# Drive products that wait for h, scans behind the LSTM step, and sums of squares on VectorE in a two-layer Mamba, LSTM and expert kernel

## The diff under test

Three things change. The `drive` product of GpSimd for the next scan waits, in periods with an LSTM, until the h of its own slot is done. The scan, with the decays issued in the periods without expert layers, moves in every slot from the end to the place behind the LSTM step, ahead of layer1 and layer0. In the attentions of chunks 5, 6 and 7 GpSimd only squares, into two tiles of the `decay` ring in turn, and VectorE adds the squares up, three tiles behind the arguments.

```diff
--- before.py
+++ after.py
@@ -578,6 +578,8 @@
     past = lambda q: q * (q + 1) // 2
     FOLD = 19 + 3 * U0
 
+    SPLIT = 5
+
     def layer1_pe(q):
         pe = nc.tensor
         pe.wait_ge(h_done, (q + 1) * CH)
@@ -764,7 +766,16 @@
         yield
         dve.wait_ge(ab_done, q + 1)
         dve.wait_ge(m_step, q * 2 + 2)
+        def add_square(i):
+            if q >= SPLIT and 1 <= i <= q:
+                dve.wait_ge(sq_done, past(q) + i + 1)
+                dve.wait_ge(ws_done, past(q) + i)
+                nc.vector.tensor_tensor(at_s[:, 1, :], at_s[:, 1, :], decay[:, i % 2, :, :].rearrange("p b t -> p (b t)"), ALU.add)\
+                    .then_inc(ws_done, 1)
+
         for i in range(q + 3):
+            if i >= 4:
+                add_square(i - 3)
             if i <= q:
                 if i >= 2:
                     dve.wait_ge(q_done, past(q) + i - 1)
@@ -777,6 +788,7 @@
                                         causal[:, :].rearrange("p (o t) -> p o t", o=1).to_broadcast([P, B, CH]),
                                         ALU.mult).then_inc(wm_done, 1)
             yield
+        add_square(q)
         yield
         yield
         dve.wait_ge(ss_summed, q + 1)
@@ -870,13 +882,18 @@
                 pool.wait_ge(wm_done, q + 1)
                 weights = at_m[:, 0, :]
             square, total = at_s[:, 0, :], at_s[:, 1, :]
-            if i:
+            at_s2 = decay[:, 0:2, :, :].rearrange("p k b t -> p k (b t)")
+            if i and q < SPLIT:
                 pool.wait_ge(ws_done, past(q) + i)
+            elif i > 2:
+                pool.wait_ge(ws_done, past(q) + i - 1)
+            if q >= SPLIT and i:
+                square = at_s2[:, i % 2, :]
             nc.gpsimd.tensor_tensor(square if i else total, weights, weights, ALU.mult).then_inc(sq_done, 1)
             pool.wait_ge(sq_done, past(q) + i + 1)
-            if i:
+            if i and q < SPLIT:
                 nc.gpsimd.tensor_tensor(total, total, square, ALU.add).then_inc(ws_done, 1)
-            else:
+            elif i == 0:
                 pool.sem_inc(ws_done, 1)
             yield
         yield
@@ -1131,7 +1148,7 @@
         put_drive(u, 0)
         yield
 
-    def put_drive(u, k):
+    def put_drive(u, k, step=0):
         pool = nc.gpsimd
         n, s_, j = u * NS + k, k // NB, k % NB
         if k < NB:
@@ -1139,18 +1156,22 @@
         rows_ready(pool, u, s_)
         if n >= 2:
             pool.wait_ge(scan_done, n - 1)
+        if step:
+            pool.wait_ge(h_done, step)
         nc.gpsimd.tensor_tensor(flat(drive[:, n % 2, :, :]), du[:, j, :], rows[:, (u * S + s_) % ROWS, 0, :], ALU.mult).then_inc(driven, 1)
         pool.wait_ge(driven, n + 1)
         pool.wait_ge(kc_done, u + 1)
         first = drive[:, n % 2, :, 0:1].rearrange("p b o -> p (b o)")
         nc.gpsimd.tensor_tensor(first, first, kc[:, j, s_, :], ALU.add).then_inc(drive_done, 1)
 
+    step_now = {"h": 0}
+
     def mamba_scan_pool(u, early):
         pool = nc.gpsimd
         for k in range(NS):
             n, j = u * NS + k, k % NB
             if k + 1 < NS:
-                put_drive(u, k + 1)
+                put_drive(u, k + 1, step_now["h"])
             yield
             if not early:
                 pool.wait_ge(weighed_done, n + 1)
@@ -1489,14 +1510,25 @@
         while slot < total or (u < NCH and done["leave"] <= LEAVE) or (u + 1 < NCH and done["pre"] <= PRE) \
                 or (i == 0 and done["fold"] <= fold_slots):
             next(lstm, None)
+            step_now["h"] = i * CH + slot + 1 if i < NCH and slot < CH else 0
             o = (slot - att) % LAYER
             if u < NCH and layer1 and att - 1 <= slot < tail - 2:
                 for _ in range({22: 1, 0: 2, 1: 2, 2: 2, 3: 1}.get(o, 0)):
                     next(burst, None)
+            wide = 0
+            heavy = layer1 is not None and slot >= att and 6 <= o < LAYER - 1 and slot < tail
+            if u < NCH and heavy and soft[1] > SOFT:
+                advance(scan, "scan", SCAN)
+            if u < NCH and layer1 is None and soft[1] > SOFT:
+                if done["scan"] == 0:
+                    for _ in range(6):
+                        next(burst, None)
+                elif done["scan"] % 2 == 0:
+                    next(burst, None)
+                if done["scan"] <= SCAN:
+                    advance(scan, "scan", SCAN)
             if layer1:
                 next(layer1, None)
-            wide = 0
-            heavy = layer1 is not None and slot >= att and 6 <= o < LAYER - 1 and slot < tail
             if layer0 and not (heavy and slot < CH) and slot >= (L0_AT if layer1 else 0):
                 next(layer0, None)
                 wide = int(k0 in L0_WIDE)
@@ -1509,16 +1541,6 @@
                 if soft[1] <= SOFT:
                     next(soft[0], None)
                     soft[1] += 1
-                elif layer1 is None:
-                    if done["scan"] == 0:
-                        for _ in range(6):
-                            next(burst, None)
-                    elif done["scan"] % 2 == 0:
-                        next(burst, None)
-                    if done["scan"] <= SCAN:
-                        advance(scan, "scan", SCAN)
-                elif heavy:
-                    advance(scan, "scan", SCAN)
                 if slot >= tail and (done["scan"] > SCAN or (layer1 and done["scan"] >= SCAN)) and done["leave"] <= LEAVE:
                     if done["scan"] == SCAN:
                         next(scan, None)
```

## The program it belongs to

```python
def step(h, inp):                       # Mamba: a scan over time for each of 16 states
    d_t, b_t, c_t, u_t = inp
    dA = jnp.exp(d_t[..., None] * A)
    h = dA * h + d_t[..., None] * b_t[:, None, :] * u_t[..., None]
    y = jnp.einsum('bds,bs->bd', h, c_t)
    return (h, y)
...
def step(carry, xg_t):                  # LSTM, 20 cells, one step for each token
    h, c = carry
    g = xg_t + h @ W_hh.T
    i, f, gg, o = jnp.split(g, 4, axis=-1)
    c = jax.nn.sigmoid(f) * c + jax.nn.sigmoid(i) * jnp.tanh(gg)
    h = jax.nn.sigmoid(o) * jnp.tanh(c)
    return ((h, c), h)
...
w = jnp.exp(-(rel[None] - mu[:, :, None]) ** 2 / (2.0 * sigma[:, :, None] ** 2))
w = jnp.where(mask[None], w, 0.0)       # mask: i <= j
norm = jnp.sqrt(jnp.sum(w * w, axis=-1, keepdims=True))
w = w / jnp.maximum(norm, EPS)
context = jnp.einsum('bji,bid->bjd', w, x)
```

## The kernel as it stood

| | before |
|---|---|
| median of 3 runs | 3049.94 us (3046.9 to 3051.22) |
| time of the profiled execution, and its span | 3049.58 us, 3047.8 us |
| PE, DVE, ACT, POOL busy | 82%, 62%, 45%, 33% |
| granted clock of TensorE, mean | 0.829 |
| chain that ended last, by engine | PE 41%, DVE 32%, ACT 12%, issue 8%, POOL 1% |
| in it: scans, LSTM product, LSTM cell operations L926, L942, L939, L936 | 7%, 6%, 4%, 3%, 3%, 2% |
| periods 1 to 5 (596 to 2242 us) | 322 to 335 us each |
| period 6, period 7, period 8 | 304, 289, 212 us |

### One profiled run, no edit

The page is one execution under the profiler, slowest core; times in us unless marked ns, Lnnn a source line. Parts: engine busy times, 40 slices in busy tenths (PEclk is TensorE's granted clock), DMA queues, the critical chain, the costliest instruction groups (busy, mean ns, idle before and its releaser), DMA issues.

```text
span 3047.8 us, 31113 instructions
## 1 busy us (share of the span) xinstructions
PE 2512.8 (82%) x7376; PEld 1272.4 (42%) x7376; DVE 1891.7 (62%) x6562; ACT 1384.6 (45%) x4624; POOL 1014.8 (33%) x913
## 2 busy tenths in 40 slices
PE   5677864489987999799978999699979996899698
PEld 1223442254444444444434444444444445444444
DVE  5575885467766777577756876677755555444322
ACT  3323333345544554455544554455534444444233
POOL 4343464135432564244523653245520002000200
PEclk8797556579995999689987999699968996898589
DMA  3232331023220332122311321123201210121021
GB/s 121 84 85 72 114 101 39 0 59 100 73 84 16 103 101 67 29 82 80 108 46 44 106 82 60 37 73 111 80 12 65 69 56 11 42 70 56 6 81 59
DMA packets 111776, 204.74 MB, mean 67 GB/s; under 512 B 14799, under 2 KB 24422, under 8 KB 111592
## 3 DMA queue, kind: packets, MB, share of 16 engines
q1 hardware_dynamic: 111592, 202.75, 22.1%
HBM read 195.36 MB, written 7.34 MB: 67 GB/s over the span
## 4 chain that ended last, share of the span: by engine, by line
PE 41%; DVE 32%; ACT 12%; issue 8%; POOL 1%; DVEq 0%; POOLq 0%; ACTq 0%
PE p_hid L651 9%; DVE state L1215 7%; PE p_turn L912 6%; ACT cell_t L926 4%; PE p_misc L668 4%; DVE cell L942 3%; DVE add_c L939 3%; DVE weighed L1224 3%; PE p_acc L668 3%; DVE p_turn L936 2%; DVE terms L828 2%; PE p_gate L465 2%; DVE hist L947 2%; PE p_hid L962 2%; PE p_up L469 1%
## 5 line engine op out<-in xcount | busy, mean ns | idle before, releaser
L912 PEld LDWEIGHTS p_turn<-hist,w_hh 22*128 22x128 f32 x2048 | 366.6, 222 | 1027.6 <-DVE hist L947 887.9
L912 PE MATMUL p_turn<-hist,w_hh 22*128 22x4 f32 x2048 | 452.2, 289 | 344.7 <-DVE hist L947 327.1
L651 PE MATMUL p_hid<-xhat,w 128*128 128x512 f32 x1024 | 580.9, 650 | 8.0 <-DVE xhat L381 7.2
L926 ACT ACTIVATE cell_t<-cell 20x4 f32<-20x4 f32 x1024 | 207.7, 203 | 679.8 <-DVE cell L942 679.8
L1142 POOL TENSOR_TENSOR drive<-du,rows 128x512 f32<-128x512 f32 x256 | 453.9, 1773 | 66.8 <-DVE p_turn L1215 28.5
L712 ACT ACTIVATE hid<-p_hid,b1f 128x512 f32<-128x512 f32 x512 | 351.8, 687 | 262.8 <-PE p_misc L668 141.2
L936 DVE SCALAR_TENSOR_TENSOR p_turn<-p_turn,cell 20x4 f32<-20x4 f32 x1024 | 170.7, 167 | 459.3 <-ACT p_turn L922 435.7
L388 POOL TENSOR_TENSOR n_rstd<-n_var,minus_half 128x4 f32<-128x4 f32 x56 | 61.7, 1103 | 1076.1 <-DVE n_var L376 1076.1
L1161 POOL TENSOR_TENSOR y<-y,weighed 128x512 f32<-128x512 f32 x192 | 242.4, 1263 | 411.1 <-DVE weighed L1224 410.4
L947 DVE SCALAR_TENSOR_TENSOR hist<-p_turn,cell_t 20x4 f32<-20x4 f32 x1024 | 162.6, 159 | 275.6 <-ACT cell_t L926 275.6
L922 ACT ACTIVATE p_turn<-p_turn 96x4 f32<-96x4 f32 x1024 | 157.9, 154 | 374.1 <-PE p_turn L912 371.3
(11 more groups left out here) (220 smaller groups left out, 3404.3 us busy)
## 6 DMA issues: line engine op xcount, KB each, us to landing
rows<-rows_dram SPq DMA_DIRECT2D x128, 512.0 KB, 5.1
w<-w_dram SPq DMA_DIRECT2D x128, 256.0 KB, 2.7
w<-in_w2T SPq DMA_DIRECT2D x128, 256.0 KB, 2.7
comb_b<-comb_dram SPq DMA_DIRECT2D x64, 512.0 KB, 4.6
rows<-comb_dram SPq DMA_DIRECT2D x128, 128.0 KB, 2.9
w<-in_w1T SPq DMA_DIRECT2D x16, 256.0 KB, 2.7
w_dram<-w SPq DMA_DIRECT2D x16, 256.0 KB, 2.1
out_xT<-result SPq DMA_DIRECT2D x8, 256.0 KB, 2.5
```

The source lines that it names most:

```text
L651: nc.tensor.matmul(p_hid[:, v % 2, :], w1[:, v // FB, (v % FB) * P:(v % FB + 1) * P], xhat[:, :], start=True, stop=True).then_inc(g_h, 1)
L912: nc.tensor.matmul(gate_bank(i)[:, :, t:t + 1], w_hh[:, :], before, start=False, stop=False, skip_group_check=True).then_inc(gates_done, 1)
L926: nc.scalar.activation(cell_t[64:64 + PE_, :], cell[32:32 + PE_, :], ACT.Tanh, scale=0.5).then_inc(cell_tanh, 1)
```

## Timing with the edit

Change in run time: -1.1%.

| | before | after |
|---|---|---|
| median, in the first comparison | 3050.58 us (3046.9 to 3051.95, 4 runs) | 3013.85 us (3009.64 to 3026.8, 4 runs) |
| ratio after to before, 95% interval | | 0.989 (0.9863 to 0.9917) |
| profiled execution: span, mean granted clock | 3047.8 us, 0.829 | 3007.9 us, 0.833 |

The account below looks back on a forecast made before the run. Between LSTM steps the serial path product, tanh, cell, h was taken to bound a slot, with VectorE's scans behind h on it when long. 3050 - 20 (scans) - 6 (last attention) - 2 (two attentions before) = 3022 us, 3004 to 3044 in 8 of 10.

Parts of the forecast that it names:

- The step that scans lose to products: LSTM periods: a scan takes 1.22 us ahead of a GpSimd product, 2.21 us behind it; some 38 us lost in scans.
- The step that the new place of the scan costs: LSTM slots: other work of VectorE now stands behind the scan, so not all 38 us come back; no separate size.
- The term for the scans, 20 us of 38: Periods with scans: nearly all scans get the short form, and 20 us of the 38 us lost come back.
- The discount for TensorE: Heavy slots: TensorE takes nearly as long as the step, so not all 38 us come back; no separate size.
- The last attention, 6 us: Last attention: tiles go at ScalarE's pace, about four late tiles times 1.2 us, about 2 us at the end.
- The attentions of periods 6 and 7, 2 us: Two attentions beside the LSTM, VectorE slowed by GpSimd: 2 us for both, as VectorE gains the additions.
- The other side: LSTM steps: late products stall VectorE 0.3 us in 160 scans, none of the 20 us comes, 3090 us; slower 0.07.

## Looking back

### Why the prediction came out right in sum, and which terms were mis-sized

The forecast was 3022 us, from 3004 to 3044 us; measured were 3013.85 us, 37 us less than before instead of 28. That the sum came near was in part luck: the mechanism that it named for the scans accounts for half of what they had to give, and what gave the other half it had taken for a cost.

**The main cause: scans of VectorE that no longer meet a running operation of GpSimd.** Each scan reads two tiles of SBUF, the on-chip memory, and the trace of the kernel before shows it at 1.22 us where it starts first and at 2.21 us where GpSimd's product started 0.14 us earlier. Behind each of the 119 scans of periods 1 to 5 that took longer than 1.3 us, the first cell operation of the LSTM step starts 0.03 us after the scan's end, so the loss goes into the step and into the time. With the product's wait for h and the scan's new place together, without the squares, the kernel was 25.8 us faster (ratio 0.9927, 0.9901 to 0.9954), and the 160 scans of periods 1 to 5 took 198.7 instead of 228.7 us, 30.0 us less, in a stretch that was 28.0 us shorter. The page SBUF — State Buffer of the Trainium skill has the rule in the section Who interferes with whom: a VectorE instruction with two SBUF inputs and a GpSimd instruction that reads SBUF contend for a pair of ports, and issue order decides which of the two is blocked. The traces agree as to who wins. The loser's extra is a little less than the overlap: the scan at 2.21 us began 1.12 us ahead of the product's end and lost 0.99 us.

**The step that scans lose to products: right, but it is half of the loss.** The prediction took the whole excess over 1.22 us a scan, 38 us with period 0, for scans that start behind a product. Only 16 of the 160 scans of periods 1 to 5 were that long, and they make 15.5 us of the 33.5 us that the 160 scans took over 1.22 us each. 103 took 1.3 to 1.5 us and make 17.8 us, because GpSimd's addition to `y` still ran when they began, for 0.31 to 0.32 us in all but one. The wait for h can't help there: with it alone, these 103 stayed as they were, 3 of the 16 long ones were left, and the kernel was 10.6 us faster (ratio 0.9968, 0.9957 to 0.998).

**The step that the new place of the scan costs: wrong in kind.** The prediction saw in it only that other work of VectorE now stands behind the scan, and took something off for that. What it does is to bring the multiplication behind the scan (`weighed`) directly behind h, the result of the LSTM step, 0.7 us earlier in the slots (one LSTM step each) with an expert operation. GpSimd then ends its addition before the next scan, or at most 0.11 us into it, and such scans still took 1.23 us at most. With the wait this clears the 103 scans. Without it GpSimd uses the time to begin its product ahead of the scan: with the new place alone 72 instead of 16 scans took over 1.5 us, and the kernel was 19.5 us slower (ratio 1.0068, 1.0045 to 1.0091).

**The term for the scans, 20 us of 38: low.** The prediction had 28.5 of its 38 us in periods 1 to 5. The excess there was 33.5 us, 30.0 us of it were given back, and the time fell by 28 us between the two traces. The discount for TensorE, said to take nearly as long as the LSTM step in a slot with an expert operation, was not needed. The other 9.2 us lay in period 0, and there nothing is seen to come back: scan time fell from 48.3 to 40.7 us, and period 1 began at 595.0 instead of 596.1 us, while in the kernel with the additions of squares alone, whose instructions up to there are those of the kernel before, it began at 593.4 us. What bounds that stretch instead was not tested.

**The last attention, 6 us: nearly right in size, wrong on what sets the pace.** It shrank by 4.8 us between the first square and the product that sums the squares over the partitions, and period 8 by 5.3 us. The prediction had ScalarE set the pace, for 4.8 us over the tiles and 2 us at the end, which makes 6.8 and was put at 6. The tiles gave 2.2 us, the end 2.6 us. ScalarE still idles, 0.74 us a late tile where it was 1.18 us, now for the argument that VectorE makes. VectorE has two operations a tile beside GpSimd's squares, the argument and the addition. Either took up to 1.5 us, where the shortest additions took 0.7 us and the argument at most 1.2 us before. That they collide with the squares as the scans do with the products fits these lengths, but no run tested it.

**The attentions of periods 6 and 7, 2 us: open.** The additions alone made the kernel 9.7 us faster (ratio 0.9974, 0.9961 to 0.9987), that is by 4 to 12 us, of which period 8 explains 5 to 6 us. So the times leave anything from nothing to 6 us for periods 6 and 7. The prediction's reason, that GpSimd slows VectorE there, was not looked at by any run. In the traces these two together took 586.6 and 584.8 us in the two kernels with this part, and 592.2, 593.0, 593.0 and 600.5 us in the four without. For period 7 alone it is 285.7 and 283.1 us against 288.5, 292.6, 292.6 and 297.0 us. But the four kernels without the part run the same instructions in these two periods and still differ by 8.5 us in period 7, more than the 2.9 us between them and the two others. It is not in the attention of that period either, from its first product to the one that sums the squares, which took 40.3 us before and 39.9 us after. TensorE's granted clock over the period was 0.83 in both kernels with the part, and 0.78 to 0.81 in those without, between its levels of 1.2 and 2.4 GHz, and the longest period is the one with the lowest clock. Whether the part raises the clock or the clock only happened to be higher was not settled.

**The other side.** It was said that products that can't begin early would end too late for the next scan. They don't: from h at 729.2 us the product ends at 731.5 us and its start value is added by 732.2 us, and the next scan is two slots on, some 4.5 us after h. VectorE's idle time ahead of the scans is 7.6 us in all, 6.6 us before.

How sure the sizes are: two executions with the same scan time (228.7 and 228.9 us) differed by 5 us in the length of periods 1 to 5, 1646.4 and 1651.8 us. So the length of periods 1 to 5 is known to some 5 us, and the medians are the better measure of the whole.

### What to carry to other kernels

Where VectorE is on the critical path and GpSimd isn't, look at the lengths of one VectorE instruction over the whole trace: one shape in three lengths (here 1.22, 1.39 and 2.2 us) was the sign of its collisions with GpSimd, and the start times say who came first. Then make the engine that has time wait for the event that releases the critical instruction; here it cost one wait, and GpSimd's longer operation was free because its loop still fitted the slots. If the critical instruction has a second wait, that one counts too: the 3 long scans that were left waited for a copy of ScalarE while the product was already free to begin.

Before a helper engine is released earlier, ask what it will do with the time. Here the same reordering was worth minus 19.5 us without the wait, of which 14.8 us lie in the periods with scans, and about 15 us on top of it (25.8 less 10.6).

### What the runs showed of the hardware

A collision cost the scan what the other operation still had to run, whichever of GpSimd's two it was, less 0.13 to 0.14 us. A scan of 1.22 us became 1.40 us with 0.31 us left of an addition, 1.84 us with 0.76 us left of a product (735.74 plus 1.27 us, against a start at 736.25) and 2.21 us with 1.12 us left. The added time is 0.18, 0.62 and 0.99 us. It holds for more than these three: all 119 scans above 1.3 us in periods 1 to 5 of the kernel before, and all 72 above 1.5 us of the kernel with only the new place, began with an operation of GpSimd running, and the time that each took over 1.22 us was what that operation had left, less 0.13 to 0.14 us. With 0.11 us or less left, none of the scans of these periods took more than 1.23 us. The other way round GpSimd's product of 1.26 us takes 2.14 us when it starts 0.14 us behind a scan.
